# Scaling the down weights of the last six inner tiles on the chip and summing their products in PSUM

**Profile.** One profiled execution on the slowest core, in us unless ns is written; L12 is line 12 of the kernel. 1 busy time (PEld: TensorE's weight loads), 2 busy tenths in 40 slices (PEclk: granted clock), 3 DMA queues, 4 the chain that ended last, 5 costly groups with the idle time before them and its releaser, 6 DMA issues.

```text
span 123.1 us, 2769 instructions; the slowest of 8 cores (120.7 to 123.1 us)
## 1 busy us (share of the span) xinstructions
PE 98.2 (80%) x964; PEld 80.6 (65%) x964; DVE 90.6 (74%) x221; ACT 81.7 (66%) x170; POOL 71.8 (58%) x80
## 2 busy tenths in 40 slices
PE   6940998497899999999967899979999989885100
PEld 6930985376579589579846899957886868643000
DVE  0028596799798965769659835669799998999892
ACT  4002332849747668448999599997989898777720
POOL 7005569869928707035080004987399999998580
PEclk9998559999999999999999999999999999999955
DMA  2899999999999999973000000000000000000005
GB/s 58 169 285 282 336 298 216 234 230 189 154 174 164 176 182 177 184 140 66 7 0 0 5 0 0 5 0 3 0 0 0 5 3 0 0 5 0 3 0 170
DMA packets 6302, 12.07 MB, mean 98 GB/s; under 512 B 272, under 2 KB 2960, under 8 KB 6160
## 3 DMA queue, kind: packets, MB, share of 16 engines
q0 software_dynamic: 2256, 5.51, 28.2%
q1 hardware_dynamic: 3088, 5.24, 14.6%
q10 hardware_dynamic: 944, 1.14, 3.7%
HBM read 16.87 MB, written 0.52 MB: 141 GB/s over the span
## 4 chain that ended last, share of the span: by engine, by line
PE 30%; POOL 25%; DVE 14%; issue 13%; ACT 10%; DMA 6%; POOLq 0%; DVEq 0%; ACTq 0%
POOL ysum L382 11%; PE bank L1119 7%; PE bank L1027 6%; DMA x_rows<-x 6%; PE bank L991 5%; PE bank L1216 5%; PE bank L1054 4%; DVE bn L688 3%; POOL h L388 3%; POOL x_rows L323 2%; DVE xnT L713 2%; POOL x_mul L360 2%; PE bank L1192 2%; DVE ysum L973 1%; DVE ysum_apart L764 1%
## 5 line engine op out<-in xcount | busy, mean ns | idle before, releaser
L382 POOL TENSOR_TENSOR ysum<-ysum,y_part 128x1024 f32<-128x1024 f32 (+1 forms) x13 | 26.7, 2057 | 13.2 <-ACT y_part L528 12.3
L764 DVE SCALAR_TENSOR_TENSOR g<-bank,gate_dq,g 128x256 f32<-128x256 f32 x37 | 17.7, 478 | 7.8 <-PE bank L1119 4.6
L1119 PE MATMUL bank<-xnT,gate 128*128 128x256 f16 x112 | 21.3, 272 | 2.0 <-DVE u L764 0.8
L1119 PE MATMUL bank<-xnT,up 128*128 128x256 f16 x112 | 21.4, 272 | 0.0
L528 ACT ACTIVATE y_part<-bank,down_dq 128x256 f32<-128x256 f32 x44 | 18.2, 492 | 2.2 <-PE bank L1119 2.2
L1119 PE MATMUL bank<-h,down 128*128 128x256 f16 x112 | 16.1, 272 | 2.3 <-DVE h L947 1.5
L764 DVE SCALAR_TENSOR_TENSOR u<-bank,up_dq,u 128x256 f32<-128x256 f32 x37 | 17.6, 475 | 0.0
L688 DVE BATCH_NORM_STATS2 bn<-x_rows 128x6 f32<-128x512 f32 x16 | 10.1, 681 | 8.4 <-DMA x_rows<-x 8.4
L1027 PE MATMUL bank<-xnT,wqkv 128*128 128x256 f16 (+1 forms) x72 | 12.7, 326 | 2.6 <-POOL wqkv L338 1.7
L991 PE MATMUL bank<-ident,x_rows 128*128 128x128 f32 x64 | 9.6, 295 | 6.1 <-POOL x_rows L323 6.0
L1119 PEld LDWEIGHTS bank<-h,down 128*128 128x128 f16 x112 | 10.3, 97 | 5.6 <-DVE u L764 1.6
(11 more groups left out here) (124 smaller groups left out, 196.2 us busy)
## 6 DMA issues: line engine op xcount, KB each, us to landing
x_rows<-x SPq DMA_DIRECT2D x3, 1024.0 KB, 19.3
down<-down_q POOLq DMA_DIRECT2D x1, 1792.0 KB, 40.1
gate<-gate_q POOLq DMA_DIRECT2D x1, 1280.0 KB, 23.1
up<-up_q POOLq DMA_DIRECT2D x1, 1280.0 KB, 30.5
x_rows<-x SPq DMA_DIRECT2D x2, 512.0 KB, 9.5
wqkv<-wqkv ACTq DMA_DIRECT2D x1, 768.0 KB, 10.0
x_res<-xT SPq DMA_DIRECT2D x1, 512.0 KB, 27.2
gate<-gate_q POOLq DMA_DIRECT2D x1, 512.0 KB, 13.3
```

What stands on the lines that cost most here:

```text
L382: nc.gpsimd.tensor_tensor(ysum[:, js[0]:], ysum[:, js[0]:], y_part[:, tile % Y_RING, js[0]:], ALU.add).then_inc(s["y_added"], 1)
L764: nc.vector.scalar_tensor_tensor(dst, ffn_out(item), scale, dst, ALU.mult, ALU.add).then_inc(s["dve_drained"], 1)
L1119: last = nc.tensor.matmul(ffn_out(item), w, moving, start=(part == 0), stop=(part == 1))
```

**Starting point.**

| what | value |
|---|---|
| median of 3 runs | 124.72 us (124.61 to 133.24) |
| profiled execution: its own time, span of the slowest core | 124.94 us, 123.1 us |
| spans of the 8 cores | 120.7 to 123.1 us |
| busy share: PE, DVE, ACT, POOL | 80%, 74%, 66%, 58% |
| chain that ended last: PE, POOL, DVE, issue, ACT | 30%, 25%, 14%, 13%, 10% |
| last gate or up drain on DVE | starts at 108.82 us |
| last down product on PE | in the group of 12 at 112.87 us |
| POOL's last addition ends, its store is issued | 119.68 us, 119.72 us |

**Computes.**

```python
x = L0_attn_x                                   # (1, 2048, 512) f32
xn = _layernorm(x, axis=-1)
# attention, one head of d = 128
qkv = jnp.einsum('bsc,cf->bsf', xn, Wqkv) + bqkv
q, k, v = (qkv[:, :, 0], qkv[:, :, 1], qkv[:, :, 2])     # after a reshape to (B, S, 3, d)
attn = jax.nn.softmax(jnp.einsum('bqd,bkd->bqk', q, k) * scale, axis=-1)
s = jnp.einsum('bqd,dc->bqc', jnp.einsum('bqk,bkd->bqd', attn, v), Wo) + bo
# feed-forward, H = 512, I = 1792, int4 weights with one scale per output and 128 inputs
Wg = dequant(gate_q, gate_s); Wu = dequant(up_q, up_s)   # [1792, 512], W[o, i] = q[o, i] * s[o, i // 128]
Wd = dequant(down_q, down_s)                             # [512, 1792]
intermediate = jax.nn.silu(jnp.einsum('bsh,ih->bsi', xn, Wg)) * jnp.einsum('bsh,ih->bsi', xn, Wu)
g = _silu(jnp.einsum('bsi,hi->bsh', intermediate, Wd))
return x + s * g
```

**Patch.** Down tiles 8 to 13 are no longer drained per tile. DVE prepares their scales (divided by a power of two per output), PE transposes them, and they are split into a bfloat16 part and a float16 remainder. Both go to DRAM and come back broadcast over the 128 partitions. DVE multiplies the integer weights by both parts, two instructions of 128x512 in 16 bits per tile: tile 8 at step 7 of the softmax, tiles 9 and 10 in the stage of pair 2, tiles 11 and 12 in that of pair 3, tile 13 in that of pair 4. PE makes three products per tile and block in place of two, and adds all six tiles up in two PSUM banks. Then DVE adds each of the four blocks to ysum once. POOL adds tiles 0 to 7 only. The silu of blocks 2 and 3 is written to PSUM, and ACT stores the attention output earlier.

```diff
+WHOLE_FROM = 8
+WHOLE = OT - WHOLE_FROM
+DOWN_EXP = 10
+DOWN_BITS = float((127 + DOWN_EXP + 127) << 23)
...
-            ys = down(2 * u - 4) + down(2 * u - 3)
-            if u < PAIRS - 1:
-                steps.append([item for n in range(HT) for item in gu[4 * n:4 * n + 4] + ys[2 * n:2 * n + 2]])
-            else:
-                steps.append(gu[:4] + ys[:2] + gu[4:8] + ys[2:4] + gu[8:] + ys[4:])
-    steps.append(down(OT - 4) + down(OT - 3))
-    last = down(OT - 2) + down(OT - 1)
-    last.sort(key=lambda item: item[2] // 2)
-    steps.append(last)
+            ys = [item for tile in (2 * u - 4, 2 * u - 3) if tile < WHOLE_FROM for item in down(tile)]
+            steps.append([item for n in range(HT) for item in gu[4 * n:4 * n + 4] + ys[2 * n:2 * n + 2]])
...
+SCALE_AT = {MAIN: (2, 7), MAIN + 1: (5, 10), MAIN + 2: (5,)}
+SCALE_ORDER = [(u, n) for u in SCALE_AT for n in SCALE_AT[u]]
...
-        return tile == OT - 1 or (tile in APART_Y and at < 2)
+        return False
...
+        y_ps, rows_ps, last_ps = bank[6:8], bank[5][0:WHOLE * HT, 2 * P:3 * P], (bank[4], bank[0])
...
+        def last_silu_at(j):
+
+            return ysum[:, j, :] if j in POOL_LAST else last_ps[j % 2][:, 0:OWN]
...
+            sp.wait_ge(s["rows_hi_ready"], 1)
+            sp.dma_start(down_rows[0].bitcast(BF16), rows_hi[:]).then_inc(s["rows_hi_stored"], 16)
+            sp.wait_ge(s["rows_lo_ready"], 1)
+            sp.dma_start(down_rows[1], rows_lo[:]).then_inc(s["rows_lo_stored"], 16)
+            sp.wait_ge(s["rows_hi_stored"], 16)
+            sp.dma_start(down_hi[:].rearrange("p t h -> p (t h)"),
+                         down_rows[0].bitcast(BF16).rearrange("k p -> (k p)").partition_broadcast(P)
+                         ).then_inc(s["down_hi_landed"], 16)
+            sp.wait_ge(s["rows_lo_stored"], 16)
+            sp.dma_start(down_lo[:].rearrange("p t h -> p (t h)"),
+                         down_rows[1].rearrange("k p -> (k p)").partition_broadcast(P)
+                         ).then_inc(s["down_lo_landed"], 16)
...
-                    if u > MAIN and not drained_by_vector(("y", tile, HT - 1)):
+                    if u > MAIN and tile < WHOLE_FROM:
...
-                    if n == 8 and u == u_last:
-                        last_silu(0)
-                    if n == 2 and u == u_last + 1:
-                        last_h_hi(1)
+                    if n % 3 == 1 and u == MAIN + 2:
+                        store_attention(n // 3)
                     drain(item)
                 if u == MAIN:
                     o_hi()
-                if u == u_last:
-                    last_h_hi(0)
-                    last_silu(1)
-                if u == u_last + 1:
-                    for j in range(HT - 1):
-                        store_attention(j)
-            store_attention(HT - 1)
+            h_hi(u_last - 1)
+            for b in range(2):
+                last_silu(b)
+                last_h_hi(b)
 
             for j in range(HT):
-                act.wait_ge(*drained(("y", OT - 1, j)))
-                nc.scalar.activation(ysum[:, j, :], ysum[:, j, :], ACT.Silu).then_inc(s["final_silu"], 1)
+                act.wait_ge(s["y_joined"], j + 1)
+                nc.scalar.activation(last_silu_at(j), ysum[:, j, :], ACT.Silu).then_inc(s["final_silu"], 1)
...
+            def scale_down():
+
+                chain(nc.vector.reduce_max(down_max[:], down_col, AX_X, apply_absolute_value=True))
+                chain(nc.vector.tensor_scalar(down_max[:], down_max[:], 2.0 ** -60, None, ALU.max))
+                chain(nc.vector.tensor_scalar(down_fit[:].bitcast(I32), down_max[:].bitcast(I32),
+                                              0x7F800000, None, ALU.bitwise_and))
+                chain(nc.vector.tensor_scalar(down_fit[:].bitcast(I32), down_fit[:].bitcast(I32), -1.0,
+                                              DOWN_BITS, ALU.mult, ALU.add))
+                for j in range(HT):
+                    last = nc.vector.tensor_scalar(down_sc[:, :, j], down_col[:, j, WHOLE_FROM:],
+                                                   down_fit[:, j:j + 1], None, ALU.mult)
+                last.then_inc(s["down_scaled"], 1)
+                chain(nc.vector.tensor_scalar(down_unfit[:].bitcast(I32), down_fit[:].bitcast(I32), -1.0,
+                                              INVERSE_BITS, ALU.mult, ALU.add))
+                nc.vector.tensor_scalar(y_scale[:], down_unfit[:], unfit[:, 2:3], None, ALU.mult)
...
+            def split_rows():
+                dve.wait_ge(s["down_turned"], 1)
+                nc.vector.tensor_copy(rows_hi[:], rows_ps).then_inc(s["rows_hi_ready"], 1)
+                dve.wait_ge(s["rows_hi_ready"], 1)
+                nc.vector.tensor_tensor(rows_lo[:], rows_ps, rows_hi[:], ALU.subtract
+                                        ).then_inc(s["rows_lo_ready"], 1)
+
+            def scale_whole(tile):
+
+                n = tile - WHOLE_FROM
+                if n == 0:
+                    dve.wait_ge(s["down_landed"], 16)
+                    dve.wait_ge(s["down_hi_landed"], 16)
+                    dve.wait_ge(s["down_lo_landed"], 16)
+                nc.vector.tensor_tensor(down_lo[:, n, :], down16[:, tile, :], down_lo[:, n, :], ALU.mult
+                                        ).then_inc(s["down_lo_made"], 1)
+                dve.wait_ge(s["down_lo_made"], n + 1)
+                nc.vector.tensor_tensor(down16[:, tile, :], down16[:, tile, :], down_hi[:, n, :], ALU.mult
+                                        ).then_inc(s["down_hi_made"], 1)
...
+            scale_down()
             accumulate_early(9)
             accumulate_early(10)
...
+                if kp == 1:
+                    split_rows()
...
+                if kp == 7:
+                    scale_whole(WHOLE_FROM)
...
-            def join_y():
-
-                dve.wait_ge(s["y_added"], APART_Y[0])
-                dve.wait_ge(*drained(("y", APART_Y[-1], 1)))
-                nc.vector.tensor_tensor(ysum[:, 0:2], ysum[:, 0:2], ysum_apart[:], ALU.add
-                                        ).then_inc(s["y_joined"], 1)
+            def join_y(j):
+
+                dve.wait_ge(s["y_added"], WHOLE_FROM)
+                dve.wait_ge(s["y_done"], j // 2 + 1)
+                nc.vector.scalar_tensor_tensor(ysum[:, j, :], y_ps[j // 2][:, (j % 2) * OWN:(j % 2 + 1) * OWN],
+                                               y_scale[:, j:j + 1], ysum[:, j, :], ALU.mult, ALU.add
+                                               ).then_inc(s["y_joined"], 1)
...
+                    if n in SCALE_AT.get(u, ()):
+                        scale_whole(SCALE_ORDER.index((u, n)) + WHOLE_FROM + 1)
+            last_h_lo(0)
+            make_last_h(1)
+            last_h_lo(1)
+
+            for j in range(HT):
+                join_y(j)
...
+            def turn_down():
+
+                pe.wait_ge(s["down_scaled"], 1)
+                pe.wait_ge(s["max_reduced"], QT * NG)
+                nc.tensor.transpose(rows_ps, down_sc[:].rearrange("p t j -> p (t j)"), ident[:]
+                                    ).then_inc(s["down_turned"], 1)
...
+            def whole_down(tile, j):
+                if tile == WHOLE_FROM and j == 0:
+                    pe.wait_ge(s["attn_stored"], HT)
+                if j == 0:
+                    if tile // 2 == PAIRS - 1:
+                        pe.wait_ge(s["last_h_lo_ready"], tile % 2 + 1)
+                    else:
+                        pe.wait_ge(s["h_lo_ready"], tile // 2 + 1)
+                    pe.wait_ge(s["down_hi_made"], tile - WHOLE_FROM + 1)
+                columns = slice(j * P, (j + 1) * P)
+                parts = ((down16[:, tile, columns], 0), (down16[:, tile, columns], 1),
+                         (down_lo[:, tile - WHOLE_FROM, columns], 0))
+                for n, (w, a) in enumerate(parts):
+                    last = nc.tensor.matmul(y_ps[j // 2][:, (j % 2) * OWN:(j % 2 + 1) * OWN], w,
+                                            h16[:, tile // 2 % H_RING, a, tile % 2, :],
+                                            start=(tile == WHOLE_FROM and j % 2 == 0 and n == 0),
+                                            stop=(tile == OT - 1 and j % 2 == 1 and n == 2))
+                if tile == OT - 1 and j % 2 == 1:
+                    last.then_inc(s["y_done"], 1)
...
+                left = len(FFN_ITEMS) - 1 - n
+                if left < 16 and n % 2:
+                    whole_down(WHOLE_FROM + 1 - left // 8, HT - 1 - left // 2 % HT)
+            for tile in range(WHOLE_FROM + 2, OT - 2):
+            for tile in range(WHOLE_FROM + 2, OT - 2):
+                for j in range(HT):
+                    whole_down(tile, j)
+            for half in range(2):
+                for tile in (OT - 2, OT - 1):
+                    for j in (2 * half, 2 * half + 1):
+                        whole_down(tile, j)
```

(39 more changed lines are left out.)

**Effect.** New time over old: 1.0446, so slower.

The changed kernel takes 130.3 us (median of 4 runs, 130.14 to 130.54) where the kernel before took 124.83 us beside it. The ratio is 1.0446 with a 95% interval of 1.0418 to 1.0473: 4.5% slower, inside the forecast range and 2.5 us above the forecast time. The ratio compares fast runs alone: one of the four runs of the kernel before took 133.24 us, in a slower state. The profiled execution took 130.37 us, with a span of 128.5 us on its slowest core.

The account below looks back on a forecast made before the run. POOL and DVE were taken to share the limit up to the last gate or up drain. From 124.7 us: 4 off for the tail, plus 2 products, 0.5 scales, 5 unhidden waits: about 128, stated 127.8 us, range 121.5 to 131.5 us.

Parts of the forecast that it names:

- The end is shorter: After the last gate or up drain: about 10 us where 14 us passed, so about 4 us won.
- The work of the products: Twelve DVE products, each at most 0.69 us, perhaps half: 4 to 8 us, 2 us of it put into the total.
- The waits: DVE products meeting POOL adds, softmax to pair 4: each waits up to 2.36 us, 6 to 10 us in all.
- The sum: Whole kernel: 124.7 - 4 + 2 + 0.5 + 5, about 128 us; 127.8 us stated.
- the chain of the scales: Small chain of instructions preparing the scales, before the tail: adds about 0.5 us of DVE time.
- The limit before the change: From 82 to 108.82 us POOL (5.86 us of every 6) and DVE (5.48 us) share the limit.
- The way to the other side: Products take 0.35 us, mostly between POOL's adds; gate and up stage ends 1 us later: 121.5 us; faster by over 2%: 0.22.

**Why the prediction was right, and which term was off.**

**The cause.** The change is slower mainly because VectorE's twelve new 16-bit products, which read two tensors in SBUF, stood still while GpSimd ran its own instructions on SBUF, in a stretch where VectorE sets the pace (from 82 to 118 us it was busy for 5.6 to 6.0 of every 6 us). A product took 0.41 us while GpSimd was idle and up to 2.46 us beside an add of 128x1024. The twelve took 13.0 us instead of 12 x 0.41 = 4.9 us, so 8.1 us were waits: about 5.2 us beside the adds of 128x1024 and 2.9 us beside GpSimd's subtractions of h and its gate and up sums. With GpSimd's adds cut to 2 columns per block the changed kernel took 125.2 us in place of 130.3 us, and against a kernel before with the same cut (124.2 us) the change cost 1.0 us and not 5.5. With the adds only split in four, all their work kept, it took 126.7 us.

**The end is shorter: right.** The prediction gave the end, after the last gate or up drain, about 10 us where 14 us had passed. It took 10.75 us in place of 14.3 us, a gain of 3.5 us against 4 forecast. In it TensorE's 45 matmuls from 117.75 us fill 4.88 us of 4.95 us. Without TensorE's third product per tile and block the kernel took 128.75 us, 1.55 us less. A part of the gain came from something that the forecast of the end did not name, and in so far the good size was luck: the silu of two blocks now lies in PSUM, so VectorE's last additions no longer read two tensors in SBUF. Beside GpSimd's additions they took 0.43 and 0.42 us in place of 1.25 and 1.30 us, and from the end of VectorE's last drain of the sum to the end of its last addition 1.9 us passed (123.62 to 125.51 us) in place of 3.6 us (117.22 to 120.83 us). That is 1.7 of the 3.5 us; the placement in PSUM was not tested alone.

**The work of the products: right, near the lower bound.** The prediction bounded one product by 0.69 us, the time of a float32 sum of that size, and thought half of it possible. It was 0.41 us. The table of modes in the Trainium skill ("VectorE: DVE Perf Modes", section "The perf-mode tier table") has tensor_tensor on bf16 data in SBUF at twice the rate of float32. The traces agree: 512 columns took 0.41 us beside 0.69 us. With the products cut to 8 columns one took 0.16 us, so about 0.15 us does not depend on the columns; if that holds for float32 too, which is an estimate, 0.26 us is left beside 0.54 us.

**The waits: right in sum, wrong in place.** Forecast were 6 to 10 us, though the parts named for it add up to 8 to 10 us, and 8.1 us came. By stage, taking 0.41 us off each product: 4.3 us in the softmax and pair 2 (forecast 2 to 3), 2.9 us in pair 3 (3 to 4), 0.9 us in pair 4 (about 3). From pair 2 on the adds are one block of two after each subtraction of h, so what counts is whether a product meets that block. The product pair at the last step of the softmax met both adds of tiles 0 and 1 (1.35 and 2.46 us), which the prediction had not singled out; of the pair of tile 13 one product met the subtraction of h and none met an add. The forecast also spoke of adds alone, while 2.9 us of the waits were beside GpSimd's shorter instructions.

**The sum: right in sign, 2.5 us too low.** Forecast was a last gate or up drain later by 7.5 us: 2 us of work, 0.5 us for the chain of the scales, and 5 us of waits after what gaps hide. It came 8.9 us later. Of the 2.5 us that the forecast was too low, 1.4 us lie there, 0.5 us in the end, and 0.4 us between the sum as written, 128.2 us, and the 127.8 us that were stated. With VectorE's products left out altogether the kernel took 123.2 us, and the drain was still 1.8 us later than before. So the products with their waits moved the drain by 7.1 us, where 2 + 5 = 7 us had been forecast; they filled 13.0 us, and the other 5.9 us did not show in the time. In the kernel without them VectorE was busy for 4.8 to 5.2 of every 6 us from 82 to 100 us, so gaps were there to take them up. And the other parts of the change, for which the prediction had put in 0.5 us, cost up to 1.8 us. That is the mis-sized term.

The traces of the kernel before and of the one without products split the 1.8 us. 0.25 us is there already at GpSimd's subtraction of h for pair 0, at 63 us, and says nothing of the change, as the cores of one run are up to 2.3 us apart there. 0.5 us comes in the softmax: from that subtraction to GpSimd's first add 12.7 us pass in place of 12.2 us, on every core. VectorE splits the rows of scales in that stretch, which fills 0.52 us in the changed kernel; this is the 0.5 us that was forecast. The remaining 1.1 us was put at nothing: from that first add to the last gate or up drain 34.4 us pass in place of 33.3 us, again on every core. GpSimd's subtractions of h for pairs 2 and 3 are 6.77 us apart in place of 5.93 us, the next two intervals are 6.35 and 6.77 us in place of 5.94 and 6.00 us. ScalarE, with the four stores of the attention output (0.6 us each) moved into the first two of these intervals, was busy for all 6.00 us from 94 us on (5.58 us before the change). That these stores are the cause was not tested alone, and they can't be all of it, since none falls into the third interval.

**The limit before the change: GpSimd's share was small.** The prediction had VectorE and GpSimd share the limit. With GpSimd's adds cut to 2 columns per block the kernel before took 124.2 us in place of 125.0 us beside it, so its adds had held it up by only about 0.8 us.

**The way to the other side.** It needed products that fall between GpSimd's adds. With the adds nearly gone the changed kernel only drew level (1.0021 to the kernel before, and 1.0 us slower than that kernel with the same cut), though 2.5 us of waits beside GpSimd's other instructions were left in it. Without any product it was faster (0.9871). So, free of collisions with the adds, the change as it stands had no gain to give; what it would give free of all collisions was not measured.

**What to carry to other kernels.**

Before moving work to VectorE, look at what its operands are and at what GpSimd does at that time. In these runs the time of a VectorE product with two inputs in SBUF was set by the GpSimd instruction that it met more than by its own size (8 columns took 2.26 us). Where the two must run together, give VectorE one operand in PSUM: the change did so for its last additions, which fell from 1.25 to 0.43 us beside GpSimd's. Or make GpSimd's instructions short: splitting each add in four won 3.6 us here with more GpSimd work. Or put the work where GpSimd is idle. Here it idled for 11.5 us of the softmax before its first add at 75.80 us, but the scales from DRAM landed only at about 77.2 us, so they would have had to be sent for earlier; that was not tried. And price work on the engine that sets the pace even when it shortens the end.

**What the runs showed of the hardware that was not expected.**

The wait alone does not decide it, as in the kernel without TensorE's third products it stood still there for 2.80 us too, and the granted clock of that stretch was 1.00. VectorE waited only once in that stage for TensorE, 0.41 us, so the dip cost little.
